# Gathering partial list columns in place, and the output attention layer ended in three groups

## What was changed

- A partial column is gathered by its own indirect transfer of just its rows (`segment_rows`), 21 of them in place of six packed ones. The copies of indices, the packs, and TensorE's products (`extract`) go; the merges read SBUF. The scatter of maxima begins at tile 2.
- The last three blocks of the output layer wait for all 16 weight tiles and then run by groups of 6, 6 and 4 output tiles (`ENDINGS`); ScalarE and VectorE finish a group while TensorE works on the next.
- VectorE builds the own rows of the lists after block 15 instead of block 12, and GpSimd's list scatters wait for the last group of the output layer.
- The counting of fallback rounds (`turn_counts`, `row_of_counts`, `greatest_degrees`, `count_rounds`) moves behind the first self products of layer 1, and the value is loaded after the gathers.
- All four self parts of layer 1 are taken before the first gathered tile. In layer 2 one of ScalarE's roundings moves ahead of a copy; one wait of GpSimd in the head layer and the block at which ScalarE takes an exponential there are changed.

```diff
@@ -75,25 +75,16 @@
     PAIRS, QUADS = T // 2, T // 4
     assert len(ROOM) == T and len(USERS) == LIST
 
-    SEGMENTS, PACK_FILL = [], []
-    for k in sorted(range(LIST), key=lambda k: -(USERS[k] % P)):
-        rows = USERS[k] % P
-        if rows:
-            pack = next((m for m, fill in enumerate(PACK_FILL) if fill + rows <= P), len(PACK_FILL))
-            if pack == len(PACK_FILL):
-                PACK_FILL.append(0)
-            SEGMENTS.append((USERS[k] // P, k, pack, PACK_FILL[pack], rows))
-            PACK_FILL[pack] += rows
-    SEGMENTS.sort()
-    PACKS = len(PACK_FILL)
-    PACKS_AFTER = 3
-
-    END_AT, COMBINE_AT, NORM_AT, EXP_AT, ELU_AT = 1, 2, 3, 7, 5
+    SEGMENTS = sorted((n // P, k, n % P) for k, n in enumerate(USERS) if n % P)
+    GATHERS = [ROOM[t] + len([u for u in SEGMENTS if u[0] == t]) for t in range(T)]
+
+    END_AT, COMBINE_AT, NORM_AT, EXP_AT, ELU_AT = 1, 2, 3, 10, 5
     MEAN_AT, MEAN_EXP_AT, MEAN_ELU_AT = 1, 3, 4
     SPLIT_AT = (6, 10, 13)
     ROUND_AT = (12, 15)
     LIST_AT, CHOOSE_AT = 7, 8
-    RANK_AT, PLACE_AT, OWN_AT, COUNT_AT = 2, 5, 12, 13
+    RANK_AT, PLACE_AT, OWN_AT = 2, 5, 15
+    LAST_TOGETHER = 3
 
     LISTS_1 = range(0, LA.H)
     LISTS_2 = range(LA.H, T)
@@ -101,7 +92,6 @@
...
@@ -224,14 +213,18 @@
         mean_min = Zs[:, 0:F]
         mean_E = Zs[:, 0:HIDDEN].rearrange("p (h d) -> p h d", h=LA.H)
 
-        packed = Rb[:, 0, 0:PACKS * F].rearrange("p (m f) -> p m f", m=PACKS)
+        def segment_rows(n, rows):
+
+            u, at = n // T, n % T
+            return Rb[0:rows, u, at * F:(at + 1) * F]
         stage_i32 = [b.bitcast(I32) for b in (xcbuf[:, 0:N], xcbuf[:, N:2 * N], Agg[:, :, :].rearrange("p t f -> p (t f)"),
                                               big[:, 0, :])]
         Agg_sorted = E1.rearrange("p (t f) -> p t f", t=T)
 
         o_out = big[:, 0, :].rearrange("p (t f) -> p t f", t=T)
         E_out = E1.rearrange("p (t f) -> p t f", t=T)
-        BANK_TILES = [slice(i, min(i + LB.per_bank, T)) for i in range(0, T, LB.per_bank)]
+        ENDINGS = (slice(0, 2 * LB.per_bank), slice(2 * LB.per_bank, 4 * LB.per_bank), slice(4 * LB.per_bank, T))
+        RECIPROCAL_BY, MINNED_BY = (2, 5, 11), (3, 8, 14)
         tiles_P = [big[:, k, :] for k in range(4)]
 
         ours = [big[:, k // 4, k % 4 * (N // 4):(k % 4 + 1) * (N // 4)].bitcast(I32) for k in range(RING)]
...
@@ -456,11 +444,6 @@
                 normed(sp, 1, (k + 1) * T // 4)
                 sp.dma_start(table[1:N + 1, :].rearrange("(t p) f -> p t f", p=P)[:, part_of, :], Hn[:, part_of, :]).then_inc(tab_in, 16)
 
-            sp.wait_ge(packs_cleared, 1)
-            sp.wait_ge(lists_in, 16)
-            for t, k, pack, at, rows in SEGMENTS:
-                sp.dma_start(pack_idx[at:at + rows, pack:pack + 1], idx_sorted[0:rows, t, k:k + 1]).then_inc(packs_in, 16)
-
             sp.wait_ge(agg_out, T * 16)
             sp.dma_start(Agg[:, :, :], maxima[1:N + 1, :].rearrange("(t p) f -> p t f", p=P)).then_inc(agg_in, 16)
 
@@ -506,8 +489,10 @@
 
                 pool.wait_ge(rows_cast, t + 1)
                 wait(pool, listed, t - 1)
-                if 2 <= t <= LA.H + 1:
+                if 2 <= t <= LA.H:
                     pool.wait_ge(S[LA]["half"], t - 1)
+                if t == LA.H + 1:
+                    pool.wait_ge(S[LA]["pv"], LA.H * POST[LA])
                 pool.tensor_tensor(key[:, t % 2, :], A8[:, t, :], iota[:, :], ALU.mult).then_inc(keyed, 1)
 
             pool.wait_ge(rows_cast, T)
@@ -525,6 +510,7 @@
 
 
             pool.wait_ge(placed, 1)
+            pool.wait_ge(S[LB]["half"], len(ENDINGS))
             for t in range(T):
                 pool.indirect_dma_start(
...
@@ -539,8 +525,6 @@
                     in_=Agg_sorted[:, t, :], in_offset=None).then_inc(agg_out, 16)
 
 
-            pool.wait_ge(counted, 1)
-            general = pool.value_load(rounds_of[0:1, T:T + 1], min_val=0, max_val=N // KEYS)
             pool.wait_ge(lists_in, 16)
             pool.wait_ge(tab_in, 5 * 16)
             backs = 0
@@ -550,13 +534,12 @@
                     pool.indirect_dma_start(
                         out=G[:, SLOT[t] + k, :], out_offset=None, in_=table,
                         in_offset=bass.IndirectOffsetOnAxis(ap=idx_sorted[:, t, k:k + 1], axis=0)).then_inc(got[t % LANDING], 16)
-                if t == PACKS_AFTER:
-                    pool.wait_ge(packs_in, len(SEGMENTS) * 16)
-                    for m in range(PACKS):
+                for n, (of, k, rows) in enumerate(SEGMENTS):
+                    if of == t:
                         pool.indirect_dma_start(
-                            out=packed[:, m, :], out_offset=None, in_=table,
-                            in_offset=bass.IndirectOffsetOnAxis(ap=pack_idx[:, m:m + 1], axis=0)).then_inc(packs_got, 16)
-                if t > PACKS_AFTER + 1:
+                            out=segment_rows(n, rows), out_offset=None, in_=table,
+                            in_offset=bass.IndirectOffsetOnAxis(ap=idx_sorted[0:rows, t, k:k + 1], axis=0)).then_inc(got[t % LANDING], 16)
+                if t > 1:
                     for _ in range(2):
                         if backs <= t - 2:
                             back(backs)
@@ -564,6 +547,8 @@
             for t in range(backs, T):
                 back(t)
 
+            pool.wait_ge(counted, 1)
+            general = pool.value_load(rounds_of[0:1, T:T + 1], min_val=0, max_val=N // KEYS)
 
             with pool.If(general > 0):
                 for t in range(T):
...
@@ -701,19 +686,20 @@
             act.wait_ge(S[LB]["v"], 10)
             act.activation(mean_min, mean_min, ACT.Exp).then_inc(mean_exp, 1)
 
+            def scaled(g):
+                act.wait_ge(S[LB]["pv"], RECIPROCAL_BY[g])
+                for t in range(ENDINGS[g].start, ENDINGS[g].stop):
+                    at = t % LB.per_bank * LB.C
+                    act.activation(o_out[:, t, :], ps[:, t // LB.per_bank, at:at + F], ACT.Copy, scale=rden[:, t:t + 1]).then_inc(out_ps, 1)
+
             def exp_out(g):
-                tiles = BANK_TILES[g]
-                act.wait_ge(S[LB]["pv"], 3 + g + 1)
+                tiles = ENDINGS[g]
+                act.wait_ge(S[LB]["pv"], MINNED_BY[g])
                 act.activation(E_out[:, tiles, :], E_out[:, tiles, :], ACT.Exp).then_inc(S[LB]["e"], 1)
 
-            act.wait_ge(S[LB]["pv"], 3)
-            for g, tiles in enumerate(BANK_TILES):
-                for t in range(tiles.start, tiles.stop):
-                    at = (t - tiles.start) * LB.C
-                    act.activation(o_out[:, t, :], ps[:, g, at:at + F], ACT.Copy, scale=rden[:, t:t + 1]).then_inc(out_ps, 1)
-                if g > 0:
-                    exp_out(g - 1)
-            exp_out(len(BANK_TILES) - 1)
+            for g in range(len(ENDINGS)):
+                scaled(g)
+                exp_out(g)
             norm(1, X, Hn, ACT.Relu)
 
             s = M["sage"]
...
@@ -727,9 +713,9 @@
             turn_inputs(LC)
             exponentials(LC)
             rows_out(LC)
+            rounded(LC, 0, 0)
             sums_out(LC)
-            for k in range(ROUNDED):
-                rounded(LC, 0, k)
+            rounded(LC, 0, 1)
             heads(LC)
 
 
...
@@ -1143,26 +1129,47 @@
                 if jb == OWN_AT:
                     own_rows()
                     dve.tensor_scalar(over[:, :], over[:, :], short[:, 0:1], None, ALU.max).then_inc(placed, 1)
-            greatest_degrees()
 
             v = Chain(dve, s["pv"])
-            full = T // LB.per_bank
-            sums = ps[:, 0:full, 0:LB.per_bank * LB.C].rearrange("p b (n c) -> p b n c", c=LB.C)
-            by_bank = lambda a: a[:, 0:full * LB.per_bank].rearrange("p (b n) -> p b n", b=full)
-            dve.wait_ge(s["pe"], T)
-            v(dve.tensor_tensor(by_bank(rden), sums[:, :, :, F], by_bank(lone), ALU.add))
-            v(dve.tensor_tensor(rden[:, T - 1:T], ps[:, full, F:F + 1], lone[:, T - 1:T], ALU.add))
-            v(dve.reciprocal(rden[:, :], rden[:, :]))
-            for g, tiles in enumerate(BANK_TILES):
+
+            def reciprocals(g):
+
+                tiles = ENDINGS[g]
+                dve.wait_ge(s["half"], g + 1)
+                whole_banks = (tiles.stop - tiles.start) // LB.per_bank
+                last = tiles.start + whole_banks * LB.per_bank
+                first_bank = tiles.start // LB.per_bank
+                sums = ps[:, first_bank:first_bank + whole_banks, 0:LB.per_bank * LB.C].rearrange("p b (n c) -> p b n c", c=LB.C)
+                by_bank = lambda a: a[:, tiles.start:last].rearrange("p (b n) -> p b n", b=whole_banks)
+                v(dve.tensor_tensor(by_bank(rden), sums[:, :, :, F], by_bank(lone), ALU.add))
+                if last < tiles.stop:
+                    v(dve.tensor_tensor(rden[:, last:tiles.stop], ps[:, last // LB.per_bank, F:F + 1], lone[:, last:tiles.stop], ALU.add))
+                v(dve.reciprocal(rden[:, tiles], rden[:, tiles]))
+
```

(113 more changed lines are left out.)

## The program it belongs to

```python
h = relu(layernorm(x));  x = x + gat(h, adj)        # layer 0: 8 heads -> elu -> output layer -> elu, + h
h = relu(layernorm(x));  x = x + sage_max(h, adj)   # layer 1
h = relu(layernorm(x));  x = x + gat_mid(h, adj)    # layer 2
h = relu(layernorm(x));  x = x + mean_pool(h, adj)  # layer 3
# the output layer of gat:
att2 = softmax(where(mask, leaky_relu(g1 + g2.T), NEG));  x0 = elu(att2 @ h2) + h
# sage_max:
mx = where(mask_without_self, h[neighbour], NEG).max(over neighbours)
neigh = where(has_neighbour, mx, h)
out = relu(layernorm(h @ W_self + b_self + neigh @ W_neigh + b_neigh) * gamma + beta)
```

## The kernel as it stood

| | |
|---|---|
| time, median of 3 runs | 973.92 us (972.64 to 974.96) |
| the profiled execution, its own time | 974.52 us |
| its span, slowest core (core 3) | 972.8 us |
| spans of cores 0 to 3 | 966.3, 972.3, 965.6, 972.8 us |
| spans of cores 4 to 7 | 945.5, 936.0, 943.1, 934.5 us |
| busy, of the span: PE, DVE, ACT, POOL | 60%, 67%, 48%, 26% |
| share of POOL L550 (the gathers) in the chain that ended last | 10% |

### One profiled run, no edit

How to read it: one execution, slowest core, us unless ns; L and a number is a source line. 1 busy time by engine, 2 the same in 40 slices (tenths; PEclk the granted TensorE clock), 3 DMA queues, 4 the chain that set the end, 5 groups by cost and what they waited for, 6 DMA issues and landing times.

```text
span 972.8 us, 20835 instructions; the slowest of 8 cores (934.5 to 972.8 us)
## 1 busy us (share of the span) xinstructions
PE 579.1 (60%) x9169; PEld 547.4 (56%) x9169; DVE 651.1 (67%) x1287; ACT 466.6 (48%) x404; POOL 249.2 (26%) x232
## 2 busy tenths in 40 slices
PE   0857989998999967768511030000004369999488
PEld 0646889888988956668511010000003369999477
DVE  3677899999999968999361200311115678999755
ACT  3688999999999812000040000000002379999122
POOL 3003011101110133361707774377740000000000
PEclk9966999999999979879856555555556689999789
DMA  8883011110110000000022221021120021000001
GB/s 249 259 291 80 22 26 46 46 34 14 46 46 2 3 2 1 1 1 1 9 52 51 54 55 32 19 54 53 52 79 1 1 89 45 21 28 3 1 7 39
DMA packets 21013, 46.56 MB, mean 48 GB/s; under 512 B 7701, under 2 KB 13782, under 8 KB 17334
## 3 DMA queue, kind: packets, MB, share of 16 engines
q1 hardware_dynamic: 15606, 35.14, 12.1%
q0 software_dynamic: 5312, 10.05, 3.9%
HBM read 41.72 MB, written 3.45 MB: 46 GB/s over the span
## 4 chain that ended last, share of the span: by engine, by line
DVE 38%; PE 18%; POOL 12%; issue 10%; ACT 10%; another core or an unknown queue 6%; DMA 5%; SPq 0%; DVEq 0%; POOLq 0%; ACTq 0%
POOL big L550 10%; DVE big L973 6%; ACT big L650 5%; DVE big L1129 5%; PE ps L1386 4%; PE ps L1391 4%; DVE cand L935 4%; PE ps L1530 3%; DMA Agg<-in_adj 3%; DVE big L971 3%; DVE Zs L868 2%; PE ps L1389 2%; DVE Zs L870 2%; DVE big L978 2%
## 5 line engine op out<-in xcount | busy, mean ns | idle before, releaser
L1386 PE MATMUL ps<-Vbuf,big 128*128 128x99 bf16 x3072 | 353.2, 210 | 35.4 <-DVE big L973 30.0
L650 ACT ACTIVATE big<-Rb,q 128x2048 int8<-128x2048 f32 x176 | 336.0, 1988 | 0.6 <-PE ps L1391 0.6
L1386 PEld LDWEIGHTS ps<-Vbuf,big 128*128 128x128 fp8e4 x3072 | 289.9, 97 | 44.6 <-DVE big L973 27.2
L1389 PE MATMUL ps<-big 128*128 128x99 bf16 x1408 | 201.1, 208 | 0.0
L1391 PE MATMUL ps<-Vbuf,AT 128*128 128x99 bf16 x1408 | 201.0, 208 | 0.0
L1391 PE MATMUL ps<-Vbuf,big 128*128 128x99 bf16 x1664 | 166.7, 208 | 0.0
L1391 PEld LDWEIGHTS ps<-Vbuf,big 128*128 128x128 fp8e4 x1664 | 153.8, 99 | 0.0
L511 POOL TENSOR_TENSOR Agg<-A,iota 128x2048 f16<-128x2048 fp8e4 x16 | 61.7, 3860 | 351.5 <-PE ps L1391 233.7
L1389 PEld LDWEIGHTS ps<-big 128*128 128x128 fp8e4 x1408 | 139.6, 99 | 0.0
L1391 PEld LDWEIGHTS ps<-Vbuf,AT 128*128 128x128 fp8e4 x1408 | 136.5, 97 | 0.0
L550 POOL DMA_INDIRECT big<-table,listbuf x128 | 121.1, 946 | 59.3 <-issue 34.3
(11 more groups left out here) (234 smaller groups left out, 869.1 us busy)
## 6 DMA issues: line engine op xcount, KB each, us to landing
Rb<-rrows SPq DMA_DIRECT2D x12, 1024.0 KB, 6.8
xcbuf<-in_adj SPq DMA_DIRECT2D x8, 1024.0 KB, 11.2
Agg<-in_adj SPq DMA_DIRECT2D x4, 1024.0 KB, 10.7
big<-in_adj SPq DMA_DIRECT2D x4, 1024.0 KB, 10.8
big<-table,listbuf POOLq DMA_INDIRECT x128
table<-Hn SPq DMA_DIRECT2D x4, 256.0 KB
out<-X SPq DMA_DIRECT2D x8, 128.0 KB, 1.8
big<-in_L_gnn_a SPq DMA_DIRECT2D x1, 256.0 KB, 3.4
```

The source lines that it names most:

```text
L650: act.activation(ours[n % RING].bitcast(I8), Rb[:, u, :], ACT.Sign, bias=q[:, jb, h:h + 1], scale=-1.0).then_inc(s["sg"], 1)
L1386: pe.matmul(ps[:, i // 2, c0 + P:c0 + P + Gc], mine[:, at], v[:, Gc:2 * Gc], start=jb == 0 and i % 2 == 0, stop=jb == T - 1, skip_group_ch ...
L1389: pe.matmul(ps[:, i // 2, c0:c0 + Gc], mine[:, at], minus[h % 2][:, WHOLE[L].index(jb), :], start=False, stop=False, skip_group_check=True)
```

## On the chip

The kernel now needs 1.7% more time.

| | before | after |
|---|---|---|
| time, median (range) of the runs | 974.44 us (972.64 to 976.45), 4 runs | 997.36 us (989.97 to 1012.58), 4 runs |
| ratio after / before | | 1.0168, 95% interval 1.011 to 1.0226 |
| the profiled execution, its own time; span | 974.52; 972.8 us | 989.97; 987.8 us |
| spans of cores 0 to 3 | 966.3, 972.3, 965.6, 972.8 us | 977.7, 987.8, 982.2, 987.3 us |
| spans of cores 4 to 7 | 945.5, 936.0, 943.1, 934.5 us | 974.7, 968.3, 973.3, 963.4 us |

The change made the kernel slower by 1.7%. Two of the four executions after were longer on cores 2 and 3 (1004.43 and 1012.58 us, against 989.97 and 990.28 us of the other two); the ratio and all that follows go by the other two.

What follows compares the result with a forecast made beforehand. GpSimd's stream of indirect transfers was taken to set the end. Core 3: 972.8 + 18.2 - 2 + 1 - 25.8 = 964; core 4: 962; slowest near 963, perhaps 953 with cheaper partial gathers. Predicted 961 us, range 944 to 982.

Steps and rivals of the forecast that it cites:

- Step 1: GpSimd's gather stream: 15 additional transfers at 1.21 us, a partial gather priced as a full one, +18.2 us.
- The 1 us for the value load behind the gathers: After the gathers: the value load moved there adds about 1 us.
- Step 2: GpSimd's idle time for the first merge goes with TensorE's extraction: -25.8 us on cores 0 to 3.
- the way to the slower side: VectorE or TensorE: the long wait is not the extraction's and comes back in the new order; about 990 us, chance 0.18.
- Step 3: Gather stage: no term for it beyond the added transfers, +18.2 us, and the removed pause, -25.8 us.
- Step 4: First gather, set by list scatters and their read-back: about 509 instead of 511.0 us, -2 us; core 4 -3 us.
- Step 5: Output layer's grouped finish makes the table earlier by some 10 us, but the lists hide that.

Runs made afterwards that it cites:

- both corrections: Changed kernel with ScalarE's exponential back behind block 7 and the table written before SyncE waits for the list scatters: 974.69 us, ratio 1.0037.

## Afterwards

### Why the prediction was wrong

**The main cause.** I forecast 961 us, faster than before; the kernel takes 1.7% more. Three costs that the forecast did not hold sit on the slowest cores, 1 and 3, and they are of like size.

The first is a number that the diff changes in passing: in the eight-head layer ScalarE takes a head's exponential behind block 10 and not behind block 7, while VectorE still wants it at block 5. ScalarE writes its blocks ahead of VectorE, so block 7 was soon enough, but block 10 is not: VectorE waits seven times (11.8 us in all), and the stage grows from 254.1 to 263.8 us on every core. With that number alone put back the changed kernel took 978.3 us, ratio 1.0081 to the kernel before against 1.0168 with it, so it is about half of the loss; with that number alone changed, the old kernel's stage became 263.8 us.

The other two come with the partial gathers. The second, 8.1 us on cores 0 to 3, is a late release: VectorE gets TensorE's result at the second product of layer 1 only 4.8 to 8.6 us after TensorE's last recorded matmul. It comes back there after the pause for the extraction is gone. The third, 9 to 11 us on cores 1 and 3, is that indirect transfers slow down late in the gather stage. With nothing but the partial gathers put into the old kernel it took 991.03 us, against 972.71 before; the other edits of the change then gave some of that back.

**Step 1, the price of the transfers: right.** I took each of the 15 additional transfers at 1.21 us, 18.2 us in all, and a partial gather at the price of a full one. On cores 4 to 7, which had hardly a pause to lose (0.8 to 2.1 us), the gather stage grew from 186.6 to 204.7 us, by 18.1. A partial gather averages 0.95 us on core 1 against 0.944 for a packed one before (core 3). Its rows hardly matter. The first three of tile 0 (100, 58 and 34 rows) and the last (2 rows), core 1:

```profile
530.87 1.01 POOL L539 DMA_INDIRECT Rb<-table,listbuf  x1 [0.27 <-issue]
532.15 1.24 POOL L539 DMA_INDIRECT Rb<-table,listbuf  x1 [0.27 <-issue]
533.67 1.07 POOL L539 DMA_INDIRECT Rb<-table,listbuf  x1 [0.27 <-issue]
...
543.06 0.85 POOL L539 DMA_INDIRECT Rb<-table,listbuf  x1 [0.27 <-issue]
```

The Trainium skill, page "Perfetto Trace Analysis", section "DMA Instruction — SWDGE (GPSIMD)", says that the profiler's end of such an instruction is when the last GpSimd DSP has generated its descriptors, not when the data has moved. The trace agrees: the last of these ends at 543.91 us, and VectorE's wait for the data ends at 545.18 us. What is paid here is the instruction's work on GpSimd, so small transfers save almost nothing. The 1 us for the value load behind the gathers came out too: from the last scatter to the first turned tile it is 12.0 us before and 13.0 after on cores 0 to 3.

**Step 2, the removed pause: it went, but its time was not gained.** I took off 25.8 us, GpSimd's idle time for the extraction on core 3, so that the partial gathers came to -7.6 us with their 18.2 us. The pause did vanish. But the wait was not the extraction's own cost. The 42 matmuls were on record after 8.0 us, and their semaphore rose 33.9 us later, on cores 0 to 3 only. With nothing but the partial gathers put into the old kernel, the late release turned up at the second product of layer 1 instead: 13.8 us from the first turned tile to VectorE's sum, against 5.1 before, and 991.03 us for the whole. In the changed kernel it is 13.2 us. I had named this as the way to the slower side, with about 990 us and a chance of 0.18. That the time came out at 990 us is in part luck: that sum had neither the exponential nor the slower transfers in it. The chance should have been higher: the row said "remote", a release that the profile could not place, and the matmul records stood at 8.0 us, so the trace did not support charging the wait to the extraction.

**Step 3, nothing else changes in the gathers: wrong on cores 1 and 3.** With the pause gone, the stage should have gone from 209.0 to 201.4 us on core 3 by my sum; it took 212.8. On cores 5 and 7, which have the same pitch from transfer to transfer (1.21 us), it took 201.9 and 201.8 us, so the sum holds where nothing slows. On all four the first 123 transfers take 150 us. On cores 1 and 3 the instructions from the 124th or 125th of the stage on take 1.2 to 2.0 us, often, instead of 0.94. Core 1:

```profile
687.99 1.26 POOL L534 DMA_INDIRECT big<-table,listbuf  x1 [0.90 <-issue]
689.52 1.91 POOL L534 DMA_INDIRECT big<-table,listbuf  x1 [0.27 <-issue]
691.71 1.19 POOL L534 DMA_INDIRECT big<-table,listbuf  x1 [0.27 <-issue]
693.16 0.95 POOL L534 DMA_INDIRECT big<-table,listbuf  x1 [0.27 <-issue]
```

The longer instructions and the longer gaps between them (0.90 us above, where 0.27 is usual) make the stage 9.3 us longer on core 1 (211.1 us) and 11.0 us longer on core 3 than on cores 5 and 7. In the old kernel no transfer of the stage took over 1.0 us on any core. There the pause on cores 0 to 3 came behind the 71st transfer of 150. The old kernel with only the partial gathers, 165 transfers without a pause, shows the long instructions too. So they come with the partial gathers; that the unbroken stream is what brings them is not shown by itself, and cores 0, 4, 5, 6 and 7 have the same stream and no such instructions.

**Step 4, the first gather: wrong in mechanism.** I held that the lists would set it, 2 us earlier than before on core 3 and 3 us on core 4. It was the table. SyncE's program waits for the list scatters before it writes the table, and the scatters now start only after the output layer; so rows that were ready at 494.6 us on core 3 were written from 503.42 us on. On cores 4 to 7 the distance from the last product to the first gather grew from 27.6 to 32.2 us. With the table written first it was 28.2 us there and 26.9 us on cores 0 to 3 (31.2 without), and the kernel took 985.0 us, ratio 1.0109 (1.0014 to 1.0205), which is not clear of the 1.0168 with the old order.

**Step 5, the grouped finish: right in direction.** I said that it makes the rows ready some 10 us sooner and that the lists hide this. On core 3 they were ready 14.4 us after the last product, and 30.1 us before. On cores 4 to 7, where no late release stretches the old end, the distance fell from 22.5 to about 14.4 us. I gave no value to the output layer itself, which is 3.6 us shorter on cores 0 to 3 and 2.3 us on the others; which of the edits there does it was not tested.

**The step that failed** is the 25.8 us that I took off for the pause, and beside it a term that I left out. I booked the partial gathers at -7.6 us in all; alone in the old kernel they cost 18 us (991.03 against 972.71 us), by the late release and the slower transfers of steps 2 and 3. And I priced only the parts that the change is named for: the moved exponential was listed in my own description of the diff and got no term, and it costs 9.7 us. On core 3, which I had at 964 us and which took 987.3, the gather stage is 11.4 us over my sum, the wait at the second product 8.2 us and the eight-head stage 9.7 us; some 6 us came back elsewhere. Why TensorE's releases are late and why transfers slow down stays open.

With the exponential put back at block 7 and the table written first, the kernel took 974.69 us, ratio 1.0037 (1.0005 to 1.007). So what the change was built for comes to slightly worse than nothing here. It takes away the pause of 17 to 26 us and some us of the finish, and pays with 18 us of additional transfers, a late release of 8 us and slower transfers on the slowest cores.

### What to carry to other kernels

Give every changed constant of a diff a term, also those in stages that the change is not about: ask for each what the consumer waits for and how far the producer must run before it gets there. A wait whose releaser the profile calls "remote", long after the producer's own records end, is not to be booked as the cost of that producer's work; removing the work may only move the wait. And when one transfer is made to wait for something, look at what else stands behind it in the same issuing engine's program.

### What the runs showed of the hardware

- TensorE's results can be seen long after its last recorded matmul. On cores 0 to 3 it was 25.3 to 33.9 us at the extraction and 2.8 to 8.3 us at the output layer's end before, and 4.8 to 8.6 us at the second product after; on cores 4 to 7 there was no delay at these places in any of the eight executions profiled. The delay at the output layer's end is gone in the changed kernel, on all cores, and cores 1 and 3 have one of 4.1 and 4.4 us at the next product instead, the first of layer 1, where the kernel before has none. The granted clock of cores 3 and 4 around the extraction is the same (0.59). Sparse extra work for TensorE in its idle time did not remove it (12.2 us in place of 13.2 from the first turned tile to VectorE's sum). The cause stays open.
- An indirect transfer issued by GpSimd costs 0.85 us for 2 rows and 0.94 us for 128 (up to 1.24 us for 58 rows, where the partial ones begin), plus 0.27 us between two of them on core 1.
- The pitch of these transfers goes by the core: 1.25 us on cores 0, 2, 4 and 6 and 1.21 us on cores 1, 3, 5 and 7 (median of the first 60 of the stage), in all eight kernels profiled.
- On cores 1 and 3 of the changed kernel, transfers from about the 124th of the stage on take up to 2.0 us. The place is not fixed: with the table written first they began at the 108th on core 3 (gather stage 216.0 us), and with both corrections at the 104th (222.1 us), and core 2 had them as well, from the 140th. Cores 4 to 7 never had them.
